# Mixture of experts on one Trainium2 core: high parts by rounding instead of a bit shift, differences on another engine, first layers seven experts ahead

**Profiler page.** How to read it: one execution, slowest core, us unless ns; L and a number is a source line. 1 busy time by engine, 2 the same in 40 slices (tenths; PEclk the granted TensorE clock), 3 DMA queues, 4 the chain that set the end, 5 groups by cost and what they waited for, 6 DMA issues and landing times. The chain is left out here.

```text
span 1281.2 us, 22096 instructions
## 1 busy us (share of the span) xinstructions
PE 995.1 (78%) x7001; PEld 610.1 (48%) x7001; DVE 1011.5 (79%) x3588; ACT 730.6 (57%) x1176; POOL 492.7 (38%) x496
## 2 busy tenths in 40 slices
PE   6588997588888799855478887887777757888876
PEld 2156773123333477511256676652222224767665
DVE  4748997766751799686799999928999869999993
ACT  4355776134456577643456676556556455666763
POOL 1336896200002499625022333215555531323321
PEclk9788998569999999976778989997888976889989
DMA  8000000612200000000000000000000000000001
GB/s 206 3 1 1 1 1 25 149 27 51 52 3 1 1 1 1 0 1 0 1 2 1 3 2 2 2 1 0 1 1 0 1 1 2 2 1 2 2 2 34
DMA packets 29353, 18.70 MB, mean 15 GB/s; under 512 B 2859, under 2 KB 28220, under 8 KB 29244
## 3 DMA queue, kind: packets, MB, share of 16 engines
q1 hardware_dynamic: 26072, 14.74, 5.4%
q10 hardware_dynamic: 3172, 2.62, 0.7%
HBM read 12.96 MB, written 4.19 MB: 13 GB/s over the span
## 5 line engine op out<-in xcount | busy, mean ns | idle before, releaser
L601 POOL TENSOR_TENSOR hl<-h,hcut 128x512 fp32r<-128x512 f32 x128 | 183.7, 1469 | 46.1 <-DVE hcut L131 46.1
L2036 POOL TENSOR_TENSOR WG<-WG,G 128x512 f32<-128x512 f32 x64 | 80.6, 1280 | 166.0 <-DVE share L2159 93.2
L1802 PEld LDWEIGHTS psum<-paired,onehot 128*64 128x64 f16 x2048 | 119.8, 208 | 29.1 <-DVE onehot L2179 15.9
L1802 PE MATMUL psum<-paired,onehot 128*64 128x64 f16 x2048 | 123.1, 288 | 10.0 <-ACT paired L1922 7.1
L993 ACT ACTIVATE P<-psum 128x1024 f32<-128x1024 f32 x64 | 65.5, 1024 | 100.7 <-PE psum L1040 100.7
L131 DVE TENSOR_SCALAR hcut<-h 128x512 uint32<-128x512 uint32 x128 | 110.0, 900 | 0.0
L681 ACT ACTIVATE h<-psum,smallT 128x512 f32<-128x512 f32 x128 | 85.2, 688 | 38.5 <-PE psum L139 38.4
L1776 PE MATMUL psum<-zT,key_inT 128*64 128x128 f32 x1024 | 91.5, 350 | 18.0 <-ACT sims L1878 12.8
L1438 POOL TENSOR_TENSOR Bu<-Bs,dtu 128x512 f32<-128x512 f32 x64 | 82.1, 1289 | 59.8 <-ACT Bs L1542 50.2
L1145 DVE TENSOR_REDUCE m<-psum 128x2 f32<-128x512 f32 x128 | 81.2, 685 | 24.0 <-PE psum L1019 21.7
L1776 PEld LDWEIGHTS psum<-zT,key_inT 128*64 128x64 f32 x1024 | 80.3, 182 | 33.7 <-ACT sims L1878 15.2
(11 more groups left out here) (302 smaller groups left out, 2404.3 us busy)
## 6 DMA issues: line engine op xcount, KB each, us to landing
slots<-attention_parts SPq DMA_DIRECT2D x32, 96.0 KB
attention_parts<-parts ACTq DMA_DIRECT2D x18, 128.0 KB, 4.0
slots<-attention_parts SPq DMA_DIRECT2D x32, 64.0 KB
xin<-in_L_attn_a_x_dram SPq DMA_DIRECT2D x4, 256.0 KB, 4.6
w<-in_L_ffn_w_dram SPq DMA_DIRECT2D x1, 1024.0 KB, 5.5
key_out<-in_L_ffn_key_out_dram SPq DMA_DIRECT2D x2, 512.0 KB
slots<-attention_parts SPq DMA_DIRECT2D x32, 32.0 KB
out_dram<-xout SPq DMA_DIRECT2D x4, 256.0 KB, 2.8
```

What stands on the lines that cost most here:

```text
L601: e.tensor_tensor(hl[:, x % 4, s, :], h[:, x % 4, s, :], hcut[:, x % 4, s, :], ALU.subtract).then_inc(low_ready, 1)
L1802: mm = e.matmul(k.psum[h * LOW:(h + 1) * LOW, O0 + 2 * q + i // 8, i % 8 * 4 * HI:(i % 8 + 1) * 4 * HI], onehot[:, a, :, n], paired[:, :, ...
L2036: e.tensor_tensor(WG[:, :, quarter], WG[:, :, quarter], G[:, p % 2, :, quarter], ALU.mult).then_inc(wg_ready, 1)
```

**Timings so far.**

| what | value |
|---|---|
| time of the profiled execution | 1283.43 us |
| its span | 1281.2 us |
| mean granted TensorE clock | 0.874 of full |
| busy: PE, DVE, ACT, POOL | 995.1, 1011.5, 730.6, 492.7 us |
| first mixture: first gating matmul starts, last rounding of a hidden layer starts | 85.02 us, 202.68 us |
| stretch 140 to 160 us (first mixture): PE, DVE, ACT, POOL busy | 20.00, 18.72, 15.37, 17.85 us, 87 matmuls, clock 1.00 |
| VectorE in the decay attention: last `y` ends, first `yn` starts | 51.80 us, 55.16 us |

**Reference program.**

```python
# decay attention, after r, k, v projections
kv = k * v
cum = jnp.cumsum(kv / jnp.clip(scale, 1e-10)[None], axis=1)
state = cum * scale[None]
y = _rmsnorm(r * state, ln_w)
return jnp.einsum('btd,ed->bte', y, Wo)
...
# mixture: 8 experts, hidden size 256, the best 2 by gate
logits = xf @ gate_w + gate_b
probs = jax.nn.softmax(logits, axis=-1)
gates, expert_idx = jax.lax.top_k(probs, K)
h = jax.nn.relu(jnp.einsum('nc,ech->neh', xf, w1) + b1)
expert_out = jnp.einsum('neh,ehc->nec', h, w2) + b2
onehot = jax.nn.one_hot(expert_idx, E, dtype=xf.dtype)
weights = jnp.einsum('nk,nke->ne', gates, onehot)
out = jnp.einsum('ne,nec->nc', weights, expert_out)
...
x = x + attn_a(layernorm(x)); x = x + mixture(layernorm(x))
x = x + attn_b(layernorm(x)); x = x + mixture(layernorm(x)); ...
```

**Patch.** The high part is now written directly as float32r by a copy (of z on DVE, of the hidden layer on ACT, of the expert weights on POOL), and the low part is the difference to it, always on DVE. POOL has no work left in the experts' loop. `AHEAD` goes from 3 to 7, with `h` eight experts deep. Only chunk 0 of the gate weights is turned before the second layers start; the other three are turned inside chunk 0's loop, in a bank of their own. The loads of the expert weights are issued in setup, behind the loads of x. The two loads are taken out of the later list of loads. In the diff "..." marks what is left out.

```diff
...
             self.dve_chunk(e, c)
-CUT = 12
-def high_part(e, dst, src):
-    return e.tensor_scalar(dst.bitcast(U32), src.bitcast(U32), CUT, CUT, ALU.logical_shift_right, ALU.logical_shift_left)
+def flat(w):
+    return w[:, :, :, :].rearrange("p e s c -> p (e s) c")
 def product(e, out, w, x, start=True, stop=True):
...
                 xr = t["L0_attn_a_x"].rearrange("b (s p) d -> p (b s) d", p=128)
                 for c in range(NC):
                     e.dma_start(xin[:, 4 * c:4 * c + 4, :], xr[:, 4 * c:4 * c + 4, :]).then_inc(load_x[c], 16)
+                e.wait_ge(load_x[NC - 1], 16)
+                e.dma_start(raw.w1[:, :, :], t["L0_ffn_w1"].rearrange("e c h -> c e h")).then_inc(raw.experts_loaded, 16)
+                e.dma_start(raw.w2[:, :, :], t["L0_ffn_w2"].rearrange("e (s p) c -> p (e s) c", p=128)).then_inc(raw.experts_loaded, 16)
             @block.scalar
             def _(e):
...
                 e.tensor_scalar(k.qscale[:, :], k.vec(V_ROT), k.vec(V_ENT), float(1.0 / HD ** 0.5),
                                 ALU.mult, ALU.mult).then_inc(fold, 1)
                 e.tensor_scalar(k.one_minus_mix[:, :], k.vec(V_MIX), -1.0, 1.0, ALU.mult, ALU.add).then_inc(fold, 1)
+                e.tensor_tensor(flat(k.w2l), raw.w2[:, :, :], flat(k.w2h), ALU.subtract).then_inc(raw.lows, 1)
             @block.sync
             def _(e):
...
                     if c >= 2:
                         e.wait_ge(yn_ready, c - 1)
                     e.activation(rst2[:, c % 2, :], k.logv[:, c % 2, :], ACT.Exp, scale=-0.5).then_inc(rs_ready, 1)
-                e.wait_ge(w_cut, 2)
-                e.activation(k.w2h[:, :, :, :].rearrange("p e s c -> p (e s) c"), raw.w2cut[:, :, :], ACT.Copy).then_inc(w2_high, 1)
             @block.vector
             def _(e):
...
                     e.memset(keep[:, b * T:b * T + 1], 0.0).then_inc(prep, 1)
                 e.wait_ge(prep, 6 + 2 * BPC)
-                def experts_apart():
-                    e.wait_ge(raw.experts_loaded, 16 * 2)
-                    high_part(e, raw.w1cut[:, :, :], raw.w1[:, :, :]).then_inc(w_cut, 1)
-                    high_part(e, raw.w2cut[:, :, :], raw.w2[:, :, :]).then_inc(w_cut, 1)
                 for c in range(NC):
                     e.wait_ge(proj, 3 * c + 2)
                     e.wait_ge(k_ready, c + 1)
...
                     e.wait_ge(step, 2 * c + 2)
                     e.wait_ge(r_ready, c + 1)
                     e.tensor_tensor(y[:, chunk(c)], state[:, c % 2, :], sr[:, chunk(c)], ALU.mult).then_inc(y_ready, 1)
-                    if c == 0:
-                        experts_apart()
+                e.wait_ge(raw.rounded, 2)
+                e.tensor_tensor(k.w1l[:, :, :], raw.w1[:, :, :], k.w1h[:, :, :], ALU.subtract).then_inc(raw.lows, 1)
                 for c in range(NC + 1):
                     if c < NC:
                         e.wait_ge(rs_ready, c + 1)
...
         pick = sb("pick", [W_ROWS, E, 128], BF16)
         gate = sb("gate", [E, N])
         gate_mm, gate_out = sem("gate_mm"), sem("gate_out")
-        zcut, zh, zl = sb("zcut", [128, 2, CW]), sb("zh", [128, N], F32R), sb("zl", [128, N], F32R)
-        h, hcut = sb("h", [128, 4, HT, CW]), sb("hcut", [128, 4, HT, CW])
-        hh, hl = sb("hh", [128, 4, HT, CW], F32R), sb("hl", [128, 4, HT, CW], F32R)
+        zh, zl = sb("zh", [128, N], F32R), sb("zl", [128, N], F32R)
+        h = sb("h", [128, E, HT, CW])
+        hh, hl = sb("hh", [128, RING, HT, CW], F32R), sb("hl", [128, RING, HT, CW], F32R)
         zeroed, logits, g, ex_ready, split = sem("zeroed"), sem("logits"), sem("gate_step"), sem("ex_ready"), sem("split")
         turned, turned_act, turned_dve = sem("turned"), sem("turned_act"), sem("turned_dve")
         hidden, h_ready, w_mm, hw_ready = sem("hidden"), sem("h_ready"), sem("w_mm"), sem("hw_ready")
         expert_done, x_done = sem("expert_done"), sem("x_done")
-        zcut_ready, hh_ready = sem("zcut_ready"), sem("hh_ready")
-        zh_ready, zl_ready, high_ready, low_ready = sem("zh_ready"), sem("zl_ready"), sem("high_ready"), sem("low_ready")
+        zh_ready, zl_ready, hh_ready, hl_ready = sem("zh_ready"), sem("zl_ready"), sem("hh_ready"), sem("hl_ready")
         JT = E * HT
-        AHEAD = 3
-        W0, GATE, SUM = 4, 6, 6
+        AHEAD = E - 1
+        W0, GATE, SUM, TURN = 4, 6, 6, 7
+        TURN_AT = {1: 1, 3: 2, 5: 3}
         def wait(e, s, v):
             if not (isinstance(v, int) and v <= 0):
...
             with e.Fori(1, NC - 1) as c:
                 body(c)
             body(NC - 1)
+        def first_chunk(c):
+            return isinstance(c, int) and c == 0
         with nc.Block() as block:
             @block.gpsimd
...
                                     base=-W_STEP * s, pattern=[[-1, E], [0, 128]], channel_multiplier=1)\
                         .then_inc(zeroed, 1)
                 e.wait_ge(zeroed, 5)
-                for c in range(NC):
-                    e.wait_ge(zcut_ready, c + 1)
-                    e.tensor_tensor(zl[:, chunk(c)], k.zT[:, chunk(c)], zcut[:, c % 2, :], ALU.subtract).then_inc(zl_ready, 1)
-                def body(c):
-                    for x in range(E):
-                        for s in range(HT):
-                            wait(e, high_ready, c * JT + x * HT + s + 1)
-                            wait(e, expert_done, c * E + (x - 3))
-                            e.tensor_tensor(hl[:, x % 4, s, :], h[:, x % 4, s, :], hcut[:, x % 4, s, :],
-                                            ALU.subtract).then_inc(low_ready, 1)
-                every_chunk(e, body)
             @block.tensor
             def _(e):
...
                         w = [a[:, x, s * 128:(s + 1) * 128] for a in (k.w1h, k.w1l)]
                         product(e, k.bank[j % 4][:, :], w, [a[:, bass.ds(c * CW, CW)] for a in (zh, zl)]).then_inc(hidden, 1)
+                def turn(c):
+                    wait(e, turned_act, c)
+                    wait(e, turned_dve, c)
+                    for q in range(4):
+                        mm = e.transpose(k.bank[TURN][0:W_ROWS, q * 128:(q + 1) * 128], part[:, 4 * c + q, :], k.ident[:, :])
+                    mm.then_inc(turned, 1)
                 def spread(c, x):
                     wait(e, hw_ready, (c * E + x - 1) * HT)
...
                         e.matmul(k.bank[SUM][:, :], k.b2[:, :], partT[:, bass.ds(c * CW, CW)], start=True, stop=False)
                     for s in range(HT):
                         wait(e, hh_ready, c * JT + x * HT + s + 1)
-                        wait(e, low_ready, c * JT + x * HT + s + 1)
+                        wait(e, hl_ready, c * JT + x * HT + s + 1)
                         mm = product(e, k.bank[SUM][:, :], [a[:, x, s, :] for a in (k.w2h, k.w2l)],
-                                     [a[:, x % 4, s, :] for a in (hh, hl)], start=False, stop=(x == E - 1 and s == HT - 1))
+                                     [a[:, x % RING, s, :] for a in (hh, hl)], start=False, stop=(x == E - 1 and s == HT - 1))
                     mm.then_inc(expert_done, 1)
                 first(0, 0)
...
                 for x in range(1, AHEAD):
                     first(0, x)
                 e.wait_ge(split, SPLITS)
-                for c in range(NC):
-                    for q in range(4):
-                        mm = e.transpose(k.bank[W0 + c][0:W_ROWS, q * 128:(q + 1) * 128], part[:, 4 * c + q, :], k.ident[:, :])
-                    mm.then_inc(turned, 1)
-                e.wait_ge(turned_act, NC)
-                e.wait_ge(turned_dve, NC)
+                turn(0)
+                first(0, AHEAD)
                 e.wait_ge(zeroed, 5)
+                e.wait_ge(turned_act, 1)
                 spread(0, 0)
                 spread(0, 1)
+                e.wait_ge(turned_dve, 1)
                 def body(c):
                     end = isinstance(c, int) and c == NC - 1
                     for x in range(E):
-                        if not (end and x + AHEAD >= E):
+                        if not (end and x) and not (first_chunk(c) and x == 0):
                             first(c + (x + AHEAD) // E, (x + AHEAD) % E)
+                        if first_chunk(c) and x in TURN_AT:
+                            turn(TURN_AT[x])
+                        if x == E - 2 and first_chunk(c):
+                            e.wait_ge(turned_act, NC)
+                            e.wait_ge(turned_dve, NC)
                         if not (end and x + 2 >= E):
                             spread(c + (x + 2) // E, (x + 2) % E)
                         second(c, x)
...
                     for s in range(HT):
                         j = x * HT + s
                         wait(e, hidden, c * JT + j + 1)
-                        wait(e, low_ready, (c * E + x - 3) * HT)
-                        e.activation(h[:, x % 4, s, :], k.bank[j % 4][:, :], ACT.Relu,
+                        wait(e, hl_ready, (c * E + x - AHEAD) * HT)
```

(66 more changed lines are left out.)

**After the run.** New time over old: 0.9822, so faster.

| | time before, us | time after, us | ratio (95% interval) |
|---|---|---|---|
| first comparison, 4 runs each | 1282.75 | 1260.35 (1256.94 to 1261.57) | 0.9822 (0.9806 to 0.9839) |
| the same kernel again, on another chip, 13 and 4 runs | 1280.69 | 1262.11 (1252.99 to 1264.72) | 0.9843 (0.9793 to 0.9893) |

The kernel is faster by 22.4 us (1282.75 less 1260.35; with a fourth run of the kernel before, its median is 1282.75 and no longer 1283.43). The head of the page of the kernel after: its span and the busy time of each engine.

What follows compares the result with a forecast made beforehand. The prediction took TensorE to set the pace in the experts' loop, 2.99 us an expert, with gains only at the edges: 12 us in the decay attention and 15 us in two mixtures make 27 us, so 1256 us, range 1247 to 1267.

Steps and rivals of the forecast that it cites:

- the mechanism in the decay attention: Decay attention: POOL's splitting of the weights holds up DVE's scan and the multiply behind it; 8.3 us back.
- The decay attention's 12 us: Decay attention: 8.3 us of stretched rows, 2.4 us of cuts on DVE and 1 us of a slowed multiply go.
- a slowed multiply: Decay attention, on DVE: a small multiply, slowed before, gives back 1 us.
- w1's and w2's differences hide on VectorE: w1's, about 2.2 us, fits DVE's 3.36 us of idle time before yn; w2's fits under TensorE's preparing-stage work.
- The steady loop stays at TensorE's pace: Experts' loop: TensorE's 2.99 us an expert stays the pace, above DVE's 2.7 us; removing POOL's work alone buys nothing.
- 7.5 us for each mixture: Each mixture: net gain at the gating less what the end gives back, 7.5 us, 15 us for two.
- 5.5 us for four more experts' first layers: Gating: 24 matmuls of first layers, 5.5 us, fill TensorE's 5.71 us of idling before it turns the weights.
- 2.5 us of turning: Gating: only one chunk's turning stands before the spread, which comes some 2.5 us earlier.
- 2 us of slow clock: Restart of TensorE behind the gating: about 2 us of slow clock may go as well.
- less 4 us at the end: Last chunk of a mixture: gives part back, about 18 us on DVE against some 14 us of TensorE.
- The last chunk is bound by VectorE: Last chunk of a mixture: with first layers done, DVE sets about 18 us for its experts.
- The way to a slower kernel: Experts' loop: without overlap 3.5 us an expert instead of 2.99, 64 experts lose 33 us, near 1300 us; slower: 0.05.

**Why the prediction was right, and which of its terms was off.**

The forecast was 1256 us, 1247 to 1267, with 27 us of gain: 12 from the decay attention and 15 from two mixtures. Measured were 1260.35 and, on another chip, 1262.11 us, that is 22.4 and 18.6 us less. The direction and the range held, and so did the mechanism in the decay attention. The shares were the wrong way round: the mixtures, to which the forecast gave the larger share, brought 7.5 us of their 15, and the decay attention is the main cause. That the first time came so near the forecast is in part luck, as 4.4 us of the 22.9 us of span there come from code that no edit touches.

**The main cause: splitting the expert weights no longer stalls VectorE in the decay attention.** Before, while GpSimd subtracted the weights' high parts (4.82 and 5.41 us for 2048 elements a partition), a scan on VectorE took 5.40 us instead of 1.22 and the multiply behind it 4.80 instead of 0.69. GpSimd's two subtractions in the kernel before, and TensorE behind the stall:

```profile
33.25 4.82 POOL L417 TENSOR_TENSOR w1l<-w,w1cut 128x2048 fp32r<-128x2048 f32 x1
38.02 5.41 POOL L419 TENSOR_TENSOR w2l<-w,w2cut 128x2048 fp32r<-128x2048 f32 x1
```

```profile
44.73 4.49 PE L440 MATMUL psum<-zT,w0T 128*128 128x512 f32 x6 [9.76 <-DVE kv L514]
```

After, no operation there is stretched. With only the handling of the weights changed (loads and rounding early, the differences on VectorE) the kernel took 1262.43 us against 1280.21, 17.8 us less; with only the mixtures changed it took 1272.09 against 1280.69, 8.6 us less; and both together were 10.0 us below the mixtures alone on one chip. So the weights' part is worth between 10 and 18 us; how much of that width is the scatter of the next paragraph stays open. With the early loads and early rounding kept and only the two subtractions put back on GpSimd, a multiply took 4.58 and a scan 5.40 us again, and the ratio to the kernel before went from 0.9822 to 0.9892. The Trainium skill (SBUF — State Buffer, Who interferes with whom) says that a VectorE instruction with two inputs in SBUF contends with a GpSimd instruction that reads SBUF. The trace agrees: all rows stretched in the decay attention have two SBUF inputs, while `kv`, a multiply that reads PSUM and one SBUF tile, took 0.68 us at 31.33 us beside GpSimd's cast, and the multiply of that kind in the experts' loop took 0.68 us both with GpSimd busy and with it idle. Of the early start, the subtractions are not the whole: with them put back the first mixture starts at 68.73 us, between the old starts and the new ones below, and the rest goes with the cuts and the loads, which were not tested apart.

**The decay attention's 12 us: the mechanism was right, the size fair.** The profiled pair shows 11.2 us by the start of the first mixture (74.39 to 63.16). In the two profiles with the old handling the start is at 74.39 and 76.50 us, and in the five with the new at 56.20, 56.25, 59.40, 63.10 and 63.16: 15.8 us less on the mean. The forecast had added the stretched rows, the cuts (the bit shifts on VectorE that made the high parts) and a slowed multiply, 11.7 us, and left out the clock. TensorE sat idle for 9.8 us behind the stall (34.97 to 44.73 us), the granted clock was 0.50 from 40 to 45 us, which is 1.2 GHz, and the next six projection matmuls took 4.49 us instead of 2.81. New and old handling also meet a slow stretch in other places, so not all of it comes back in every run.

**The forecast that w1's and w2's differences hide on VectorE held.** They were to fit where VectorE is idle anyway. That of w1 took 2.29 us, and `yn`, the next operation there, still waited 1.16 us for ScalarE; that of w2 took 2.28 us and ended at 61.14, before the preparing stage's last copy on ScalarE at 61.43.

**The steady loop stays at TensorE's pace: right, with a small cost.** The middle chunks take 25.21 and 25.11 us against 24.76 and 24.64, 0.45 us more each. Part of that is the chunk's edge, where the bias matmul now waits 0.17 to 0.34 us for the add on VectorE, which stands behind the differences. The 2.9 us an expert taken off GpSimd bought nothing here.

**The failed term: 7.5 us for each mixture. Measured were 4.0 and 3.5 us.** The forecast's pieces were 5.5 us for four more experts' first layers done while TensorE waits for the gating, 1.45 us of waiting and 2.5 us of turning (transposing the gate weights, four transposes a chunk) taken out of the way to the first spread (the matmul that spreads an expert's gate weight over the partitions), 2 us of slow clock, less 4 us at the end; they add up to the 7.5. The step that failed is the way behind the gating, some 6 us of that sum: the forecast let three of the four chunks' turnings leave it and booked that as gain, without booking them where they went. They went into chunk 0's loop. From the first turning to the add that ends chunk 0 the two mixtures took 32.69 and 32.06 us before, and 31.65 and 31.63 after, so the whole stretch gained 1.0 and 0.4 us. Chunk 0 pays for each turning 0.76 us (two experts in 7.06 us instead of 6.30): 0.44 us go by from the four transposes to the next matmul, and later TensorE waits about 0.4 us for a difference, as VectorE waited 1.2 to 1.4 us for ScalarE's copy of what was turned.

In the first mixture the path from the gating's end to the bias matmul (which opens the sum of chunk 0) is 4.95 us shorter (8.91 to 3.96), chunk 0 is 3.9 longer, the middle ones 0.9 together, the last 3.9 shorter: 4.0 us. In the second: 2.9 shorter, 2.5 longer, 0.9 longer, 3.9 shorter, so 3.5. The last chunk's 3.9 us are what the experts ahead brought, more than the 1.5 (5.5 less 4) of the forecast; that error hid part of the other.

**The last chunk is bound by VectorE: right, 20.05 us instead of the 18 forecast.** The 18 us do not follow from the forecast's own 2.7 us of VectorE an expert, which make 21.6 for eight. Its pace is 2.59 us an expert, and TensorE waits 0.49 us for the difference in an expert that still has a spread beside it, and 0.96 in the last two. Running seven experts ahead still pays: with three ahead the mixtures took 5.9 and 3.9 us more, 2.5 us of that in the last chunk and the rest mostly in a slow restart behind 5.7 us of idling (granted clock 0.50, 1.2 GHz, for 5.95 us in the first mixture).

**The way to a slower kernel did not come about.** It was that multiply, rounding and difference would not overlap and an expert would take 3.5 us. They overlap well enough: 2.59 us an expert where nothing else limits, below TensorE's 2.99. How near it lay shows with the hidden layer's differences on GpSimd: 1271.39 us, TensorE waiting for the difference in every second expert of chunk 0.

**What was not forecast: 4.4 us from code that did not change.** Behind the second mixture the first profiled pair has 743.11 and 738.72 us. It is no gain of the change: the same kernel profiled again has 742.86 there, and all eight profiles lie between 737.4 and 743.1 without order.

**What to carry to other kernels.**

A two-input operation of VectorE that takes several times what its like takes is worth a look at what GpSimd reads in that stretch; removing that work, or moving it under a stage where VectorE is idle, can be worth more than a whole engine's load taken out of a loop that another engine limits. When work is moved out of a serial gap, charge it where it lands: in a loop bound by its own engine it costs its time again, and the waits for the copies that hang on it (0.76 us for each turning here, of which the transposes are 0.44). When a term is added up, sum the whole stretch in which the work lies before and after, and not only the gap. And a difference taken from the rounded value puts two engines in series, so the second of them has to be a quick one.

**What the runs showed of the hardware.**

- The same instructions from the launch to the first mixture took 56.20, 56.25, 59.40, 63.10 and 63.16 us in five runs. The spread is TensorE's: the first six projection matmuls took 2.84, 4.54 or 5.49 us (granted clock from 20 to 25 us 1.00, 0.67 and 0.78, and from 25 to 30 us 1.00, 0.99 and 0.53), and the first four of the layer norm before them 1.96 or 3.75. For these four the granted clock reads 1.00 from 10 to 15 us in the quick and in the slow runs alike, so it does not show what slowed them. A third difference lies in the attention's output, where four matmuls took 2.88 us in the slowest run (granted clock 0.67 from 45 to 50 us) and 1.88 in the run that started its mixture at 56.25 (1.00 from 40 to 45 us). The Trainium skill (TensorE: Matmul & The Clock Gate, Part 1) says that the number of slow matmuls at a kernel's start varies from run to run. The trace agrees, and here it moves the whole first stage by 7 us.
- GpSimd is slower beside VectorE as well: its cast of 2048 elements took 2.82 us while VectorE's cuts and multiplies ran, and 1.89 when started earlier. Its subtraction of 512 elements in the loop took 1465 ns before, beside VectorE's cuts, and 1290 ns with no such cuts beside it; VectorE's cut took 907 ns on the mean in that loop, and 0.43 us where GpSimd was idle. The cut has one SBUF input, so it is not only operations with two that are stretched.
